# A four-layer graph network on one core: VectorE's order in layer 2's finish, and the split of the edge units around the sort

## What was changed

VectorE's loop in layer 2's finish runs one turn longer. In turn t it does averaged of group t, then the x and variance block of group t-3, then joined of group t-1. The carried rows, 25 small matmuls, got two PSUM banks of their own and come in four portions: two ahead of the loop, one at the head of turn 2 and one at the head of turn 4, on TensorE as on ScalarE; TensorE no longer waits for all four copies ahead of the loop. AHEAD goes from 20 to 15, so that the 55 edge units are split into 15 ahead of the first turn of the sort, and 5, 6, 6, 5, 6, 6 and 6 behind the odd ones (before: 20, and 5 behind each).

```diff
+CARRY_AT = (2, 4)
...
-AHEAD = 20
+AHEAD = 15
...
-        carry_banks = (pa[0], pa[1], pb[0], pb[1])
+        carry_banks = [ph.ps(f"carried{i}") for i in range(2)]
...
-                for w in range(NT):
-                    lt = nc.tensor.matmul(carry_banks[w // 8][:, w % 8 * D:(w % 8 + 1) * D], sel[:, w * P:(w + 1) * P], car[:, :],
-                                          start=True, stop=True)
-                    if w % 8 == 7 or w == NT - 1:
-                        lt.then_inc(carry, 1)
-                pe.wait_ge(kept, 4)
+
+                def carries(i):
+                    if i >= 2:
+                        pe.wait_ge(kept, i - 1)
+                    for w in range(8 * i, min(8 * i + 8, NT)):
+                        lt = nc.tensor.matmul(carry_banks[i % 2][:, w % 8 * D:(w % 8 + 1) * D], sel[:, w * P:(w + 1) * P], car[:, :],
+                                              start=True, stop=True)
+                    lt.then_inc(carry, 1)
+
+                carries(0)
+                carries(1)
                 for t in range(NG + 2):
+                    if t in CARRY_AT:
+                        carries(2 + CARRY_AT.index(t))
...
-                for i, bank in enumerate(carry_banks):
+                def keep_carries(i):
                     w, n = 8 * i, min(8, NT - 8 * i)
                     act.wait_ge(carry, i + 1)
...
+                keep_carries(0)
+                keep_carries(1)
                 for t in range(NG + 1):
+                    if t in CARRY_AT:
+                        keep_carries(2 + CARRY_AT.index(t))
...
-                for t in range(NG + 2):
+                for t in range(NG + 3):
...
-                    if 1 <= t <= NG:
-                        u = t - 1
-                        w, n = GROUPS[u]
-                        dve.wait_ge(first, u + 1)
-                        if u >= 2:
-                            dve.wait_ge(acted, u - 1)
-                        v.tensor_tensor(both[:, u % 2, 0:n * P], pb[u % 2][0:D, 0:n * P], T.own[0:D, w * P:(w + n) * P], ALU.add).then_inc(joined, 1)
-                    if t >= 2:
-                        u = t - 2
+                    if t >= 3:
+                        u = t - 3
                         w, n = GROUPS[u]
                         ws = slice(w, w + n)
                         dve.wait_ge(second, u + 1)
...
+                    if 1 <= t <= NG:
+                        u = t - 1
+                        w, n = GROUPS[u]
+                        dve.wait_ge(first, u + 1)
+                        if u >= 2:
+                            dve.wait_ge(acted, u - 1)
+                        v.tensor_tensor(both[:, u % 2, 0:n * P], pb[u % 2][0:D, 0:n * P], T.own[0:D, w * P:(w + n) * P], ALU.add).then_inc(joined, 1)
```

More of the change, by code:

```diff
@@ L2386, in _ @@
             def _(act):
-                for i, bank in enumerate(carry_banks):
+                def keep_carries(i):
                     w, n = 8 * i, min(8, NT - 8 * i)
                     act.wait_ge(carry, i + 1)
-                    nc.scalar.copy(carried[:, w:w + n, :], bank[:, 0:n * D].rearrange("p (w d) -> p w d", d=D)).then_inc(kept, 1)
+                    nc.scalar.copy(carried[:, w:w + n, :],
+                                   carry_banks[i % 2][:, 0:n * D].rearrange("p (w d) -> p w d", d=D)).then_inc(kept, 1)
+                keep_carries(0)
+                keep_carries(1)
                 for t in range(NG + 1):
+                    if t in CARRY_AT:
+                        keep_carries(2 + CARRY_AT.index(t))
                     if t < NG:
```

## The program it belongs to

```python
edge_index = jnp.stack([src, dst])            # 53125 edges, sorted by dst, 3125 nodes, 64 features
h = relu(layernorm(x)); x = x + L0(h, ...)    # segment sums and maxima over src, then an MLP
h = relu(layernorm(x)); x = x + L1(h, ...)    # attention over src -> dst, 8 heads
h = relu(layernorm(x)); x = x + L2(h, edge_attr_64, ...)
h = relu(layernorm(x)); x = x + L3(h, ...)    # similarity-weighted sums over src

def L2(node_emb, edge_emb, ...):
    msg_in = concatenate([edge_emb, node_emb[senders], node_emb[receivers]])
    h = silu(msg_in @ W1_msg + b1_msg)
    edge_messages = h @ W2_msg + b2_msg
    node_messages = segment_mean(edge_messages, receivers)
    hu = silu(concatenate([node_emb, node_messages]) @ W1_upd + b1_upd)
    return hu @ W2_upd + b2_upd
```

## Where the time went without the edit

| what | value |
|---|---|
| time, median of 3 | 3170.77 us (3169.61 to 3173.38) |
| the profiled execution's own time | 3168.21 us |
| its span | 3166.4 us |
| busy in the span: GpSimd, VectorE, TensorE, ScalarE | 70%, 42%, 20%, 16% |
| granted TensorE clock, mean of the span | 0.576 of full speed |
| the sort by source, VectorE's 28 operations ahead of which it can wait for ScalarE's copy of a turn: idle before them, in all | 15.4 us |
| GpSimd's first gather of layer 3, start and idle before it | 2549.44 us, 63.19 us |

### One profiled run, no edit

How to read it: one execution, slowest core, us unless ns; L and a number is a source line. 1 busy time by engine, 2 the same in 40 slices (tenths; PEclk the granted TensorE clock), 3 DMA queues, 4 the chain that set the end, 5 groups by cost and what they waited for, 6 DMA issues and landing times. The chain is left out here.

```text
span 3166.4 us, 14581 instructions
## 1 busy us (share of the span) xinstructions
PE 643.9 (20%) x3384; PEld 477.8 (15%) x3385; DVE 1318.1 (42%) x1864; ACT 496.7 (16%) x463; POOL 2202.2 (70%) x2299
## 2 busy tenths in 40 slices
PE   5421130002410000001888850001000600000001
PEld 5411110001300000001567630000000400000001
DVE  8888875102210000008466642242435405353455
ACT  2200007111100000001100122232323211221220
POOL 0177777777677777777777767777776367777774
PEclk8765565555555555555899975555555555555555
DMA  9211124212355766654355424333332132323231
GB/s 330 97 25 14 14 27 110 51 33 64 78 50 54 62 61 59 64 56 58 80 136 150 111 51 81 98 108 108 92 124 80 21 63 72 89 72 90 72 90 48
DMA packets 195122, 248.82 MB, mean 79 GB/s; under 512 B 138380, under 2 KB 149229, under 8 KB 187510
## 3 DMA queue, kind: packets, MB, share of 16 engines
q0 software_dynamic: 74048, 114.24, 19.7%
q1 hardware_dynamic: 62950, 104.45, 10.3%
q10 hardware_dynamic: 58064, 29.51, 8.2%
HBM read 154.12 MB, written 93.93 MB: 78 GB/s over the span
## 5 line engine op out<-in xcount | busy, mean ns | idle before, releaser
L808 POOL DMA_INDIRECT l0g_rows<-in_rec_s,ents x440 | 427.8, 972 | 138.5 <-issue 133.8
L763 POOL DMA_INDIRECT l1g_rows<-tab,srct x440 | 416.2, 946 | 144.5 <-issue 133.8
L763 POOL DMA_INDIRECT l2g_rows<-tab,ep_rows x440 | 416.1, 946 | 134.1 <-issue 134.1
L763 POOL DMA_INDIRECT l3g_rows<-tab,others x440 | 415.2, 944 | 134.1 <-issue 134.1
L1268 POOL DMA_INDIRECT ep_rows<-recp,entd x352 | 348.9, 991 | 107.3 <-issue 107.3
L1465 DVE TENSOR_TENSOR l1s_A<-l1s_A,l1s_mk 110x4096 f32<-110x4096 f32 x1 | 4.4, 4422 | 539.9 <-ACT l1s_A L1442 539.9
L1720 PE MATMUL l1a_pa<-l1a_g,l1a_wt 128*128 x1296 | 168.8, 290 | 0.0
L1720 PEld LDWEIGHTS l1a_pa<-l1a_g,l1a_wt 128*128 128x128 f32 x1296 | 158.3, 202 | 24.1 <-issue 24.1
L2250 DVE COPY l2g_mix<-l2g_q 128x64 f32<-128x64 f32 x12 | 2.7, 228 | 318.2 <-ACT l2g_mix L2221 318.2
L2596 DVE COPY l3g_filled<-l3g_q 128x65 f32<-128x65 f32 x12 | 2.7, 228 | 310.9 <-ACT l3g_filled L2565 310.9
L2657 PE MATMUL l3t_nmp<-ident,l3t_nmb 128*64 128x128 f32 x2 | 0.7, 448 | 583.6 <-DVEq L2674 583.6
(11 more groups left out here) (566 smaller groups left out, 2446.8 us busy)
## 6 DMA issues: line engine op xcount, KB each, us to landing
l1a_g<-g SPq DMA_DIRECT2D x54, 390.0 KB
recp<-ep_rows ACTq DMA_DIRECT2D x11, 1320.0 KB, 5.7
g<-l1g_rows ACTq DMA_DIRECT2D x10, 1430.0 KB, 25.3
sums<-l0s_sums SPq DMA_DIRECT2D x10, 1408.0 KB
sums<-l2o_sums SPq DMA_DIRECT2D x9, 1408.0 KB
sums<-l3o_sums SPq DMA_DIRECT2D x9, 1408.0 KB, 5.4
rowsd<-ep_rows POOLq DMA_DIRECT2D x8, 1452.0 KB, 5.8
ep_rows<-rowsd SPq DMA_DIRECT2D x8, 1452.0 KB, 6.6
```

The costliest lines, as they stand in the source:

```text
L763: nc.gpsimd.indirect_dma_start(out=ring.rows[:, s, j, :], out_offset=None, in_=table, in_offset=bass.IndirectOffsetOnAxis(ap=index(b, s, j ...
L808: nc.gpsimd.indirect_dma_start(out=rows[:, j, :], out_offset=None, in_=K.a["rec_s"], in_offset=bass.IndirectOffsetOnAxis(ap=K.by_src.ent[: ...
```

## Measured

New time over old: 0.9941, so faster.

| | median, us | lowest to highest | n |
|---|---|---|---|
| before | 3170.19 | 3168.59 to 3173.38 | 4 |
| after | 3152.47 | 3149.66 to 3153.46 | 4 |

The ratio is 0.9941, with a 95% interval of 0.9924 to 0.9959: 17.7 us less at the medians, where the forecast was 3153.4 us, 17.4 less than its base of 3170.8. The profiled execution after took 3153.46 us, the slowest of its four, so that the two traces differ by 14.8 us (spans of 3166.4 and 3151.6 us) and not by 17.7.

The account below looks back on a forecast made before the run. GpSimd's gathers were taken to bound the kernel, idle before the sort's end and before layer 3. From 3170.8 us, 5.4 for the sort and 12 for layer 2's finish came off: 3153.4 us, range 3147 to 3160.

Parts of the forecast that it names:

- what either place saves reaches the end: Sort and layer 2's finish: GpSimd stands idle in both, so what VectorE's chain saves in either should reach the end.
- The finish, forecast at 12 us less: Layer 2's finish: the new order walked through seven groups brings the variance's last scaling 12 us earlier.
- the block of x and variance would slip into the wait for the first product: Layer 2's finish: the block of x, about 2.6 us, falls into VectorE's 3.05 us wait, its second product long done.
- the 2506.4 forecast: Layer 2's finish: the variance's last scaling comes at 2506.4 us instead of 2518.53.
- the price of a turn: Layer 2's finish: a turn, 8.5 us before, becomes bounded by TensorE at 1.06 + 1.96 + 1.96, 5.0 us.
- The rest up to layer 3's first gather: From the variance's last scaling to layer 3's first gather: claimed unchanged.
- eight of these small matmuls: Layer 2's finish: eight carried-row matmuls counted in turn 2, 3.5 us, as 25 take 11.1.
- The sort, forecast at 5.4 us less: Sort: 5.8 us less waiting for the first turn, less 0.3 to 0.5 us given back; net 5.4 us.
- 5.8 were forecast: Sort's first turn: VectorE's wait of 7.20 us falls by 5.8 us with 15 units ahead.
- 1.4 us had been left for it: Sort's first turn: an ordinary wait for a turn's first half stays, about 1.4 us by estimate.
- the give-back: Sort: the sixth unit in five windows between turns may give back 0.3 to 0.5 us.
- its way to a slower end: Staging stores land late beside the table's zero rows, windows overrun by 1 us or more, layer 2 gains nothing: 3178 us.

## Review

### Why the prediction's total was right and both of its terms were off

**The main cause** is VectorE's new order in layer 2's finish, where the x and variance block of a group is done one turn later, inside the wait for the next group's first product. With that order alone, everything else as before, the kernel took 3154.53 us beside 3167.49, 13.0 us less; in the traces the stretch from the finish's first gather to layer 3's first fell from 96.2 to 80.1 us. The whole change gave 17.7 us (ratio 0.9941, 0.9924 to 0.9959). The rest is the sort's: 15 units of edge features ahead of its first turn instead of 20, alone, gave 3.7 us (ratio 0.9988, 0.9979 to 0.9997).

**The prediction said that GpSimd bounds the kernel, and that what either place saves reaches the end: right.** Timed alone, the two parts gave 3.7 and 13.7 us, together 17.4. A single pair of traces would have misled here: in it the sort's gain is lost, for the most part in layer 1's product loop (253.1 us before, 256.7 after). But that loop lasted 253.1 to 256.4 us in four traces with 20 units ahead and 253.7 to 256.7 in four with 15.

**The finish, forecast at 12 us less: the mechanism right, the term too small.** The prediction said that the block of x and variance would slip into the wait for the first product, and that TensorE would then bound a turn. It did: within the full turns TensorE had no idle time, and VectorE's waits for it fell from 24.5 to 11.3 us. VectorE itself is close behind, as it waits for only 0.57 us in a turn of 4.78 (0.38 and 0.19). The last scaling of the variance came at 2504.54 us, not at the 2506.4 forecast, in a trace whose finish began at the same time as before. The step that failed is the price of a turn. It was put at 5.0 us, by adding the durations of TensorE's rows, 1.06 + 1.96 + 1.96. The rows overlap at their ends: from start to start it was 0.99, 1.89 and 1.90 us (2483.58, 2484.57, 2486.46, 2488.36), 4.78 in all. The Trainium skill, in "Perfetto Trace Analysis", section "Tensor Engine Instruction (MATMUL, LD_WEIGHTS)", says that the profiler works a matmul's end out from the instruction's size and doesn't observe it; the trace agrees, with rows of 1.96 us whose successor starts 1.90 us later. TensorE ran without a gap from the second group's transposes (2467.18) to the last full product (2497.89). The durations of the rows in between add to 32.4 us and their starts span 30.7, so that by this count the overlap makes 1.7 of the 1.9 us. From the finish's first gather to the variance it was 65.3 to 65.5 us in three traces with the old order and 50.9 to 51.3 in five with the new one. The rest up to layer 3's first gather, which the prediction left unchanged, took 30.9 us before and 29.9 after, but it scatters from 29.3 to 30.9 over the eight traces. The whole stretch has a mean of 95.4 us with the old order and 80.9 with the new one, 14.5 us less.

**The carried rows: right that they don't matter much.** The prediction had counted eight of these small matmuls, 3.5 us, in the third turn; from start to start they took 3.47 us there. With the portions alone and VectorE's old order the kernel took 3168.02 us, in one run, beside 3167.49: no gain. In the changed kernel they give TensorE an earlier start (first transposes at 2463.47 instead of 2467.85 us) and take it back in the third turn (2473.54 instead of 2473.27), where a portion stands ahead of the transposes.

**The sort, forecast at 5.4 us less: two sizes off.** In each of the sort's 14 turns TensorE transposes blocks, ScalarE copies half of them, and VectorE waits for the first copy. The wait for the first turn fell from 7.20 to 0.88 us, 6.3 us less where 5.8 were forecast, as 1.4 us had been left for it. The 13 other waits of the kernel before took 8.2 us together, 0.63 each, so 1.4 was the price of two of them. But the give-back, put at 0.3 to 0.5 us for a sixth unit between turns in five places, is one single wait of 2.7 us at the seventh turn (3.0 and 4.3 us in two other traces of kernels with 15 units ahead), where 0.57 is usual: 2.1 us and more. A sixth unit costs its turn next to nothing by its own work: the turns behind the other groups of six wait 0.57 us, as before. What costs is that a group of six opens the next staging buffer, whose earlier store took 14.7 us to land. With the groups split 5, 5, 5, 6, 6, 6, 7, so that this buffer is opened one group later, the wait fell to 0.57 us, the sort ended at 132.1 us instead of 134.3 and 136.0 in two traces of the changed kernel, and the kernel took 3151.68 us beside 3154.75. The forecast had named stores that land late as its way to a slower end, and had left them out of its sum. That both sizes were off is read from the traces; the time of this part alone, 3.7 us, has an interval of 1.0 to 6.7 and doesn't exclude 5.4.

How long that store takes is seen in the DMA view of the kernel after, from 50 to 82 us (each queue with its kind, packets, MB and share of 16 engines; then the issues, with KB each and the median us to landing):

```profile
DMA packets 14988, 6.29 MB, mean 197 GB/s; under 512 B 14669, under 2 KB 14669, under 8 KB 14669
...
q1 hardware_dynamic: 14636, 2.92, 70.6%
q10 hardware_dynamic: 350, 3.35, 40.7%
...
recp<-ep_rows ACTq DMA_DIRECT2D x3, 1320.0 KB, 9.3
tab<-hn SPq DMA_DIRECT2D x3, 800.0 KB, 13.3
tab<-hn SPq DMA_DIRECT2D x1, 12.5 KB, 20.6
```

SyncE's queue, which writes the zero rows of the tables here (three times 800 KB, and 12.5 KB), has 14,636 packets of 200 B on average. They take 70.6% of the engines' time for 2.92 MB, and the units' stores share the engines with them. The one that ScalarE waited for took 14.7 us; over the whole kernel the same store lands in 6.6 us at the median. The Trainium skill, in "DMA: Bandwidth & Descriptors", section "Issuing engines are not separate DMA queues", says that transfers issued from different engines run on the same 16 DMA engines and interleave. The trace agrees, with the two queues' shares of the same engines above and 14.7 us for a store beside the zero rows. That the zero rows are the cause was not tried by moving them. A flood of small packets isn't needed for a late landing: in the kernel before, from 8 to 50 us, the same store took 20.4 us at the median of three, while SyncE's queue moved 13.47 MB in 1801 packets.

The two errors, 1.1 to 1.7 us too much for the sort and 1.7 to 2.5 too little for the finish, nearly cancelled. That 3153.4 us stood so close to the 3152.5 measured is luck in that part, and the total alone would have hidden both.

### What to carry to other kernels

Draw the ring of a pipelined loop from its waits. Where an engine waits for a product and then does work that nobody needs soon, one group more of delay puts that work into the wait. What then bounds the loop is read from start to start, not from the sum of row durations. Where a change only moves the points at which buffers are opened, look up when each buffer's last transfer lands, and what else is on the DMA engines then: one late landing can cost more than all the work that was moved. And take a part's gain from the part alone, timed, when another stage of the kernel scatters by as much as the gain.

### What the runs showed of the hardware

In layer 2's finish TensorE's granted clock didn't rise with more work. The views of the stretch from 2454 to 2500 us, the kernel before and then after (us, busy and count of TensorE, its weight loads, VectorE, ScalarE and GpSimd, granted clock, DMA share, GB/s):

```profile
2454.00:2500.00 46.00, 30.59 (x107) 20.79 (x107) 16.66 (x37) 7.65 (x13) 24.94 (x25) 0.50 0.10 18
```

```profile
2454.00:2500.00 46.00, 40.98 (x138) 26.99 (x138) 22.83 (x54) 10.03 (x17) 24.91 (x25) 0.50 0.10 18
```

TensorE was busy for 31 and then for 41 of 46 us, and the clock stayed at 0.50, the lower of its two levels (1.2 GHz), in both. In the kernel after, its rows follow each other without idle time from 2467 to 2500 us, and that stretch shows 0.50 too. In the same trace the clock was 0.88 on average from 50 to 64 us, in the sort, with TensorE busy for 10.7 of 14 us. So a high busy share alone didn't bring the higher level here; what made the difference was not tried. The full turns of the finish, 4.78 us each and 5.26 in the one with the last carried row, are all at the lower level.

A transfer of 12.5 KB, a column of single values, took 20.6 us to land, where the units' stores of 1320 KB beside it took 9.3 us at the median. It was issued on SyncE's queue right behind an 800 KB store of zeros that took 20.3 us, so how much of the 20.6 us is its own isn't shown.
